# Cross attention in a decoder layer: the loop's round holds four steps in place of two

## The chip, the cores and the metric

The kernel runs on one core of a Trainium2 chip. The metric is the device time of one execution in microseconds (us). Each of the core's engines (TensorE, called PE in the profile; VectorE, DVE; ScalarE, ACT; GpSimd, POOL; SyncE, SP, which here only issues transfers) runs its own instruction stream, and they meet only through semaphores. The profile prints TensorE's weight loads apart, as PEld. An engine has a sequencer that reads its stream: register arithmetic, waits and branches are done there, and the profile shows them as DVEq, PEldq and so on. The smallest difference that counts here is 0.2% of the time, 1.2 us.

## The reference

A decoder layer over 32 sequences of 128 tokens with 128 features. Three parts follow one another, each added to a stream `x`: a gated slot attention, the cross attention, and a mixture of experts. The change is in the cross attention alone:

```
h   = layernorm(x[b])                                  # 128 x 128
q,k,v = h @ Wq.T + bq, ctx[b] @ Wk.T + bk, ctx[b] @ Wv.T + bv
for each of 16 heads (8 features each):
    s = q_h @ k_h.T / sqrt(8) + attn_mask + spatial_bias[b, head] + directional_bias
    o_h = softmax(s) @ v_h
x[b] += concat(o_h) @ Wo.T + bo
```

The bias of one sequence is 16 x 128 x 128 floats, 1 MB, and is read from memory for each sequence. It is passed both as spatial and as directional bias, which is why the kernel works with half scores and a factor of two (`scale=-2.0` in the minimum).

## The kernel before

The stream `X` stays in SBUF as 32 tiles of 128 x 128. Every part is a software pipeline written out by hand. The cross attention's unit is a *step*, numbered n. In step n an engine does a share of the work of five neighbouring sequences: the layer norm of sequence n+3 (DVE L1034, L1039, L1044, POOL L1111, L1114), the query and key projections of n+2, the scores of n+1 (PE L873, then DVE L1026, which adds the bias, writes `c_P` and keeps each row's minimum in `c_min`), the exponentials and the transposes of n (ACT L954, PE L907, DVE L1062), and the value mix, denominators and output projection of n-1 (PE L920, DVE L1057, PE L896 and L897, DVE L1066). Buffers alternate by n mod 2, so code is written for a pair of steps.

The order of the work on an engine is the order in which the Python functions `x_tensor`, `x_scalar`, `x_vector` and `x_pool` issue it. There is no scheduler. On DVE a step begins with the mask of sequence n+2 (`masks`, L1051, output `c_cm`) and the statistics (L1034), goes on with four groups of four L1026 with copies (L1062) between them, and ends with L1057, L1062, L1066, L1072 and L1044. POOL builds `c_bias` (L1121, 4.6 us each) from the transferred bias and `c_cm`, and separates the heads' keys (L1126). SP's stream (`x_loads`, L1143 onwards) has a loop of its own over the transfers: it waits at L1153 until POOL has used up a buffer, and then issues the next 1 MB in two halves.

Which steps are in the loop: each of the four compute engines runs steps -3 to 1 written out with constants (`x_peeled`, mixed with the last ticks of the slot attention), then the loop `x_loop` (L1138), then steps 28 to 32 written out, mixed with the first ticks of the experts. The loop counts m from 1 to 13 and does steps 2m and 2m+1, thus steps 2 to 27 in 13 rounds. In the loop m is in a register. So each wait for a count such as `4 * n + 4`, and each address that depends on n, takes an instruction or two of register arithmetic in the sequencer ahead of it (they show as ALU_OP or, where two are packed together, FUSED_REGOPS). In steps that are written out these are constants.

```
with engine.Fori(1, B // 2 - 2, 1) as m:      # B = 32
    step(m, 0, True, True, True, True, True)
    step(m, 1, True, True, True, True, True)
```

Of the kernel before, what the change touches and what calls it, by code (L numbers as in the profile page):

```python
# [15 lines left out]
B, T, D = 32, 128, 128  # L16
# [34 lines left out]
def decoder(nc, x, ctx_in, fside, amask, kmask, g_wq, g_wk, g_wv, g_wf, g_norm, g_wo,  # L51
# [6 lines left out]
    with stack:  # L58
# [182 lines left out]
        def setup_identity(pool):  # L241
            fill(pool, (minus_half, -0.5), (minus_one, -1.0), (slot_eps, GK * EPS), (eps_tile, EPS), (ident, 0.0))
            keep(pool, ident, ALU.not_equal, 0, [[-1, 128]], 1, other=1.0)
            pool.sem_inc(s_ident, 1)
# [511 lines left out]
        def gsa_rstd(pool, p):  # L756
            need(pool, G["aggr"], 2 * (p + 1))
            need(pool, G["rstd"], p)
            need(pool, G["neg"], p)
            nc.gpsimd.tensor_tensor(lower[:, 0:2], meanvar[:, 0:2, 0], minus_one[:, 0:2], ALU.mult).then_inc(G["lower"], 1)  # L760
            nc.gpsimd.tensor_tensor(vareps[:, 0:2], meanvar[:, 0:2, 1], eps_tile[:, 0:2], ALU.add).then_inc(G["vareps"], 1)
            need(pool, G["lower"], p + 1)
            need(pool, G["vareps"], p + 1)
            need(pool, G["xn"], p)
            nc.gpsimd.tensor_tensor(rstd[:, 0:2], vareps[:, 0:2], minus_half[:, 0:2], ALU.pow).then_inc(G["rstd"], 1)
            need(pool, G["rstd"], p + 1)
            nc.gpsimd.tensor_tensor(neg_mean[:, 0:2], lower[:, 0:2], rstd[:, 0:2], ALU.mult).then_inc(G["neg"], 1)
# [368 lines left out]
            step(n // 2, n % 2, *(0 <= n + k < B for k in (3, 2, 1, 0, -1)), parts)  # L1136

        def x_loop(engine, step):  # L1138
            with engine.Fori(1, B // 2 - 2, 1) as m:
                step(m, 0, True, True, True, True, True)  # L1140
                step(m, 1, True, True, True, True, True)

        def x_loads(sp):  # L1143

# [366 lines left out]
        @blk.sync  # L1511
        def _(sp):
            setup_sync(sp)
            x_loads(sp)
            f_stores(sp)

        @blk.gpsimd
        def _(pool):
            gsa = lambda *a: gsa_pool(pool, *a)
            cross = lambda *a: x_pool(pool, *a)  # L1520
            experts = lambda *a: f_pool(pool, *a)
            setup_identity(pool)
            gsa_rstd(pool, 0)
            setup_slot_masks(pool)
            gsa_peeled(gsa, 0)
            setup_lora(pool)
            setup_constants(pool)
            for t in range(1, 6):
                gsa_peeled(gsa, t)
            gsa_loop(pool, gsa)  # L1530
            for t in range(PAIRS - 2, PAIRS + 1):
                gsa_peeled(gsa, t)
            pool.wait_ge(G["xn"], PAIRS)
            x_peeled(cross, -3)
            gsa_peeled(gsa, PAIRS + 1)
            pool.wait_ge(s_xw, XW)
            pool.wait_ge(s_wcopy, 6)
            pool.wait_ge(s_dconst, 5)
            x_peeled(cross, -2)
            gsa_peeled(gsa, PAIRS + 2)  # L1540
            x_peeled(cross, -1)
            gsa_peeled(gsa, PAIRS + 3)
            for n in range(0, 2):
                x_peeled(cross, n)
            x_loop(pool, cross)
            for n in range(B - 4, B - 2):
                x_peeled(cross, n)
            pool.wait_ge(C["xn"], B)
            f_peeled(experts, -1)
            x_peeled(cross, B - 2)  # L1550
            f_peeled(experts, 0, (0,))
            x_peeled(cross, B - 1, (0,))
            f_peeled(experts, 0, (1,))
            x_peeled(cross, B - 1, (1,))
            f_peeled(experts, 0, (2, 3))
            x_peeled(cross, B)
            f_peeled(experts, 1)
            f_loop(pool, experts)
            for t in range(GROUPS - 2, GROUPS + 1):
                f_peeled(experts, t)  # L1560

        @blk.scalar
        def _(act):
            gsa = lambda *a: gsa_scalar(act, *a)
            cross = lambda *a: x_scalar(act, *a)
            experts = lambda *a: f_scalar(act, *a)
            setup_loads(act)
            nc.scalar.preload_act_table_set("natural_log_exp_and_others")
            gsa_normalise(act, 0)
            for t in range(0, 2):  # L1570
                gsa_peeled(gsa, t)
            act.wait_ge(s_const, 1)
            for t in range(2, 6):
                gsa_peeled(gsa, t)
            gsa_loop(act, gsa)
            for t in range(PAIRS - 2, PAIRS + 1):
                gsa_peeled(gsa, t)
            act.wait_ge(s_dconst, 5)
            act.wait_ge(s_xw, XW)
            x_peeled(cross, -3)  # L1580
            gsa_peeled(gsa, PAIRS + 1)
            x_peeled(cross, -2)
            gsa_peeled(gsa, PAIRS + 2)
            x_peeled(cross, -1)
            gsa_peeled(gsa, PAIRS + 3)
            for n in range(0, 2):
                x_peeled(cross, n)
            x_loop(act, cross)
            for n in range(B - 4, B - 2):
                x_peeled(cross, n)  # L1590
            act.wait_ge(s_small, SMALL)
            act.wait_ge(G["x1"], PAIRS)
            f_peeled(experts, -1)
            x_peeled(cross, B - 2)
            f_peeled(experts, 0, (0,))
            x_peeled(cross, B - 1, (0,))
            f_peeled(experts, 0, (1,))
            x_peeled(cross, B - 1, (1,))
            f_peeled(experts, 0, (2, 3))
            x_peeled(cross, B)  # L1600
            f_peeled(experts, 1)
            f_loop(act, experts)
            for t in range(GROUPS - 2, GROUPS + 1):
                f_peeled(experts, t)

        @blk.vector
        def _(dve):
            gsa = lambda *a: gsa_vector(dve, *a)
            cross = lambda *a: x_vector(dve, *a)
            experts = lambda *a: f_vector(dve, *a)  # L1610
            dve.wait_ge(s_x[0], 16)
            gsa_stats(dve, 0)
            dve.wait_ge(s_x[1], 16)
            gsa(0, 0, False, False, False, False, False, True)
            setup_vector_0(dve)
            gsa(0, 0, True, False, False, False, False, False)
            dve.wait_ge(s_masks, 1)
            dve.wait_ge(s_x[2], 16)
            gsa(1, 1, False, True, False, False, False, True)
            setup_vector_1(dve)  # L1620
            gsa(1, 1, True, False, False, False, False, False)
            setup_vector_2(dve)
            gsa_peeled(gsa, 2)
            dve.wait_ge(s_x[3], 16)
            gsa_peeled(gsa, 3)
            dve.wait_ge(s_x[4], 16)
            dve.wait_ge(s_x[5], 16)
            for t in range(4, 6):
                gsa_peeled(gsa, t)
            gsa_loop(dve, gsa)  # L1630
            for t in range(PAIRS - 2, PAIRS + 1):
                gsa_peeled(gsa, t)
            dve.wait_ge(G["xn"], PAIRS)
            dve.wait_ge(G["x1"], 2)
            x_peeled(cross, -3)
            gsa_peeled(gsa, PAIRS + 1)
            dve.wait_ge(s_km, 16)
            x_peeled(cross, -2)
            gsa_peeled(gsa, PAIRS + 2)
            x_peeled(cross, -1)  # L1640
            gsa_peeled(gsa, PAIRS + 3)
            dve.wait_ge(G["x1"], PAIRS)
            for n in range(0, 2):
                x_peeled(cross, n)
            x_loop(dve, cross)
            for n in range(B - 4, B - 2):
                x_peeled(cross, n)
            dve.wait_ge(C["xn"], B)
            dve.wait_ge(C["x2"], 2 * GROUP)
            f_peeled(experts, -1)  # L1650
            x_peeled(cross, B - 2)
            f_peeled(experts, 0, (0,))
            x_peeled(cross, B - 1, (0,))
            f_peeled(experts, 0, (1,))
            x_peeled(cross, B - 1, (1,))
            f_peeled(experts, 0, (3,))
            f_peeled(experts, 0, (2,))
            x_peeled(cross, B)
            dve.wait_ge(C["x2"], B)
            f_peeled(experts, 1)  # L1660
            f_loop(dve, experts)
            for t in range(GROUPS - 2, GROUPS + 1):
                f_peeled(experts, t)

        @blk.tensor
        def _(pe):
# [31 lines left out]
            for n in range(0, 2):  # L1698
                x_peeled(cross, n)
            x_loop(pe, cross)  # L1700
            for n in range(B - 4, B - 2):
                x_peeled(cross, n)
            f_peeled(experts, -1)
            x_peeled(cross, B - 2)
# [36 lines left out]
```

## Time and profile before

| | us |
|---|---|
| median of 3 runs (606.97 to 607.69) | 607.34 |
| the profiled execution | 606.25 |
| its span, first to last instruction | 604.5 |
| PE busy over the span | 541.3 (90%) |
| DVE busy | 483.6 (80%) |
| ACT busy | 398.9 (66%) |
| POOL busy | 355.8 (59%) |

The profiled execution's own time is 1.7 us longer than its span, and 1.1 us shorter than the median. In the page's forty slices the cross attention is the stretch in which the DMA engines move 150 GB/s, from about 200 to 440 us. The loop itself runs from about 240 to 430 us. How to read the rows further down: a timeline row is the start, the duration, engine, line, operation and names, and in square brackets the idle time of the engine just ahead of it and who ended it. "issue" there means that the engine waited for its own sequencer, and for nobody else. A vector instruction's end overlaps the start of the next by some 0.08 us, so distances are best taken from start to start.

### The profile page before, as it was taken

Reading aid. Unit: us, or ns where it says so; the run is one execution under the profiler, and the core shown is the slowest. Engines: PE = TensorE matmul, PEld = TensorE weight load, DVE = VectorE, ACT = ScalarE, POOL = GpSimd, SP = SyncE. Lnnn points to the kernel's source line nnn. Section 1 sums busy time; section 2 is a strip of 40 time slices with the busy share of each in tenths; the row PEclk is TensorE's granted clock in tenths of the full one; section 3 lists DMA queues with packets and bytes.
Section 4 is the critical chain, followed back from the end, with each engine's and each line's share of the span. In section 5 each row is a group of like instructions: output and inputs, shape, how many; then the busy total and the mean of one; then the engine's idle time right before and its main releaser. Section 6 shows DMA issues by size and latency. Waiting matters only on the chain.

```text
span 604.5 us, 17398 instructions
## 1 busy us (share of the span) xinstructions
PE 541.3 (90%) x5328; PEld 414.4 (69%) x5328; DVE 483.6 (80%) x1945; ACT 398.9 (66%) x1033; POOL 355.8 (59%) x362
## 2 busy tenths in 40 slices
PE   4689999999998578999999999999988899999986
PEld 3466777777776436777777777776767678778864
DVE  2577887888876449999999999999987788888872
ACT  2768878788774238999999999999964333333221
POOL 6235455554554667888888888888842333334430
PEclk9899999999998759999999999999987999999999
DMA  5920000000000175888988888888700000000000
GB/s 153 243 33 1 1 2 0 0 0 0 2 0 2 28 120 109 155 153 154 155 154 153 153 151 147 147 148 152 140 2 2 1 18 20 18 17 17 18 19 17
DMA packets 84423, 42.40 MB, mean 70 GB/s; under 512 B 4378, under 2 KB 84132, under 8 KB 84388
## 3 DMA queue, kind: packets, MB, share of 16 engines
q1 hardware_dynamic: 83234, 41.63, 37.5%
q10 hardware_dynamic: 1154, 0.33, 0.2%
q8 instruction: 18, 0.29, 0.2%
q14 instruction: 17, 0.14, 0.1%
HBM read 39.86 MB, written 2.10 MB: 69 GB/s over the span
## 4 chain that ended last, share of the span: by engine, by line
PE 43%; DVE 12%; issue 5%; POOL 3%; ACT 2%; DVEq 1%; ACTq 0%; POOLq 0%
PE banks L1227 10%; DVE c_P L1026 6%; PE banks L907 6%; PE banks L873 5%; PE banks L920 5%; PE banks L1251 5%; PE banks L896 3%; PE banks L886 2%; POOL c_bias L1121 2%; DVE c_min L1026 1%; DVE shared L1062 1%; ACT shared L1284 1%; PE banks L897 1%; PE banks L1214 1%; PE banks L1221 1%
## 5 line engine op out<-in xcount | busy, mean ns | idle before, releaser
L1121 POOL TENSOR_TENSOR c_bias<-c_fside,c_cm 128x2048 f32<-128x2048 f32 x32 | 146.2, 4569 | 30.6 <-DVE c_cm L1051 19.3
L954 ACT ACTIVATE c_P<-c_P,c_min 128x128 f32<-128x128 f32 x512 | 156.7, 391 | 2.6 <-DVE c_min L1026 2.4
L1026 DVE CUSTOM_DVE_ANT_0 c_P<-banks,c_bias 128x128 f32<-128x128 f32 x512 | 116.4, 284 | 5.7 <-issue 3.1
L907 PE MATMUL banks<-ident,c_P 128*128 128x128 f32 x512 | 76.1, 282 | 5.8 <-DVE shared L1062 5.1
L907 PEld LDWEIGHTS banks<-ident,c_P 128*128 128x128 f32 x512 | 58.9, 144 | 31.9 <-issue 27.2
L1062 DVE COPY shared<-banks 128x512 f32<-128x512 f32 x96 | 65.7, 685 | 0.0
L1227 PE MATMUL banks<-um,lb_s 128*128 128x512 f32 x192 | 55.8, 406 | 2.7 <-ACT shared L1284 1.9
L1463 POOL TENSOR_TENSOR xs<-shared,xs 128x512 fp32r<-128x512 f32 x8 | 10.8, 1348 | 67.0 <-ACT xs L1294 67.0
L1284 ACT ACTIVATE shared<-banks,bi_col 128x512 f32<-128x512 f32 x32 | 22.0, 688 | 38.5 <-PE banks L1227 38.5
L1227 PEld LDWEIGHTS banks<-um,lb_s 128*128 128x128 f32 x192 | 34.2, 188 | 19.0 <-ACT shared L1284 12.5
L1026 DVE DVE_READ_ACCUMULATOR2_ANT c_min<- 128x1 f32 x512 | 42.8, 84 | 0.0
L794 POOL TENSOR_TENSOR shared<-shared 128x512 f32<-128x512 f32 x16 | 20.4, 1276 | 37.2 <-ACT shared L585 37.2
L873 PE MATMUL banks<-shared,c_q 32*128 32x512 f32 x256 | 38.4, 670 | 1.0 <-DVE X L727 0.5
L453 PEld LDWEIGHTS banks<-shared 128*128 128x128 f32 x256 | 29.8, 191 | 11.9 <-DVE shared L680 11.9
L920 PE MATMUL banks<-shared,c_vpad 128*32 128x128 f32 x1024 | 34.6, 276 | 0.0
L1126 POOL TENSOR_TENSOR shared<-c_k,k_mask 128x512 f32<-128x512 f32 x32 | 33.2, 1039 | 1.6 <-ACT c_k L971 1.6
L920 PE MATMUL banks<-shared,c_ones 128*32 128x128 f32 x1024 | 33.8, 273 | 0.0
L1289 ACT COPY shared<-banks 128x512 f32<-128x512 f32 x8 | 4.7, 587 | 42.5 <-PE banks L1201 42.5
L453 PE MATMUL banks<-shared 128*128 128x64 f32 x256 | 31.9, 278 | 0.8 <-DVE shared L680 0.8
L1413 DVE SCALAR_TENSOR_TENSOR shared<-banks,neg_bi,shared 128x512 f32<-128x512 f32 x32 | 23.5, 749 | 11.2 <-PE banks L1227 10.7
L1251 PE MATMUL banks<-woT,shared 128*128 128x128 f32 x256 | 30.7, 278 | 1.9 <-DVE shared L1413 1.9
L1251 PEld LDWEIGHTS banks<-woT,shared 128*128 128x128 f32 x256 | 29.2, 192 | 3.9 <-DVE shared L1413 3.9
(195 smaller groups left out, 1309.1 us busy)
## 6 DMA issues: line engine op xcount, KB each, us to landing
c_fside<-in_fside_Bx16xSxS_dram SPq DMA_DIRECT2D x64, 512.0 KB, 7.1
c_ctx<-in_ctx_dram SPq DMA_DIRECT2D x32, 64.0 KB, 5.2
out_dram<-shared SPq DMA_DIRECT2D x8, 256.0 KB, 2.3
X<-in_x_dram SPq DMA_DIRECT2D x3, 512.0 KB, 5.4
kmask_sb<-in_mask_BxS_bf_dram SPq DMA_DIRECT2D x1, 512.0 KB, 7.2
X<-in_x_dram SPq DMA_DIRECT2D x2, 128.0 KB, 3.0
c_P<-in_L_ffn_wi_dram SPq DMA_DIRECT2D x1, 256.0 KB
c_P<-in_L_ffn_lora_B_dram SPq DMA_DIRECT2D x1, 256.0 KB
```

Source lines behind the costliest of these rows:

```text
L453: last = nc.tensor.matmul(bank(4)[:, 256 * b + GM * h:256 * b + GM * h + GM], Am[:, 4 * (h // 2) + 2 * b + h % 2, :], sp_[:, q, b, GM * h: ...
L873: nc.tensor.matmul(bank(SCORE_BANKS[i]), qx[rows, o, :], kbd[rows, o, :, :].rearrange("p j s -> p (j s)"), start=True, stop=True).then_inc ...
L907: last = nc.tensor.transpose(bank(2 + i % 2)[:, 128 * j:128 * j + 128], P[:, q, XG * i + j, :], ident[:])
L920: last = nc.tensor.matmul(bank(7)[32 * i:32 * i + 32, 128 * w:128 * w + 128], block, PTs[:, o, i, 128 * j:128 * j + 128], start=(j == 0), ...
L954: last = nc.scalar.activation(P[:, par, h, :], P[:, par, h, :], ACT.Exp, bias=mn[:, par, h:h + 1], scale=-1.0)
L1026: last = nc.vector.tensor_tensor_reduce(out=P[:, o, h, :], in0=bank(SCORE_BANKS[i])[:, 128 * j:128 * j + 128], in1=fm[:, o, h, :], scale=- ...
L1062: nc.vector.tensor_copy(PTs[:, q, i, :], bank(2 + i % 2)).then_inc(C["ptD"], 1)
L1121: nc.gpsimd.tensor_tensor(fm[:, q, :, :], fs[:, q, :, :], bc(cm[:], XH), ALU.add).then_inc(C["fm"], 1)
L1126: nc.gpsimd.tensor_tensor(kbd[:, q, :, :], bc(kx[:], XG), inner(k_mask[:], 128), ALU.mult).then_inc(C["kbd"], 1)
L1227: last = nc.tensor.matmul(out, weight[:, a, :], moving[:, b, :], start=start and k == 0, stop=stop and k == len(PASSES) - 1, **also)
L1251: last = nc.tensor.matmul(bank(7)[:, 128 * b:128 * b + 128], hT[:, c, 128 * b:128 * b + 128], woT[:, c, :], start=(c == 0), stop=(c == FC ...
L1284: nc.scalar.activation(r1[:, c, :], bank(2 + c % 2), ACT.Relu, bias=bi_col[:, c:c + 1]).then_inc(M["r1"], 1)
```

## The change

The loop counts in twos, from 1 to 11, and its round does four steps: 2m, 2m+1, 2(m+1), 2(m+1)+1. That is six rounds, steps 2 to 25. Steps 26 and 27 are written out with constants like 28 and 29, on each of the four engines. SP's loop over the transfers stays as it is. What a step computes, its order inside, its buffers and its waits stay as they are.

```diff
         def x_loop(engine, step):
-            with engine.Fori(1, B // 2 - 2, 1) as m:
-                step(m, 0, True, True, True, True, True)
-                step(m, 1, True, True, True, True, True)
+            with engine.Fori(1, B // 2 - 3, 2) as m:
+                for k in range(2):
+                    step(m + k, 0, True, True, True, True, True)
+                    step(m + k, 1, True, True, True, True, True)
...
             x_loop(dve, cross)
-            for n in range(B - 4, B - 2):
+            for n in range(B - 6, B - 2):
                 x_peeled(cross, n)
```

The last edit stands likewise in the streams of POOL, ACT and PE.

Before, the first step of a round on DVE stands like this, from the last instruction ahead of the loop. `ISA` at L1139, L1051, L1034 and L35 is packed register arithmetic (FUSED_REGOPS in the trace), REGISTER_ALU a single such operation.

```order
L1044 TENSOR_SCALAR c_xn<-X,meanvar,rstd 128x128
L1139 UNCONDITIONAL_BRANCH
L1139 ISA
L1051 ISA
L1051 SCALAR_TENSOR_TENSOR c_cm<-kmask_sb,half_mask 128x128
L35 REGISTER_ALU
L1034 ISA
L1034 BN_STATS stats<-X 128x6
L35 ISA
```

The loop's branch comes back to the `ISA` at L1139, which every round passes. After the change, the third step of a round on DVE follows the second one so:

```order
L1072 COPY c_vpad<-banks 128x16x8
L1044 TENSOR_SCALAR c_xn<-X,meanvar,rstd 128x128
L35 ISA
L1051 ISA
L1051 SCALAR_TENSOR_TENSOR c_cm<-kmask_sb,half_mask 128x128
L35 REGISTER_ALU
L1034 ISA
L1034 BN_STATS stats<-X 128x6
L35 ISA
L42 REGISTER_ALU
```

The register instructions of a round's first step are all still there; the REGISTER_ALU and the branch at L1139 between the steps are not. The loop's end on DVE, in the kernel before:

```order
L1066 ISA
L1066 TENSOR_TENSOR X<-banks,X 128x128
L1072 COPY c_vpad<-banks 128x16x8
L1044 TENSOR_SCALAR c_xn<-X,meanvar,rstd 128x128
L1139 REGISTER_ALU
L1139 COMPARE_AND_BRANCH
L1051 SCALAR_TENSOR_TENSOR c_cm<-kmask_sb,half_mask 128x128
L1034 BN_STATS stats<-X 128x6
L1026 ISA c_P,c_min<-banks,c_bias 128x128
```

These rows stand there after the change too, but what follows the branch is step 26, where it was step 28.

## Rows read from the trace of the kernel before

**Rows 1.** Windows of whole stages: length, each engine's busy us (instructions), clock, DMA.
```profile
core 0: us, PE busy (x) PEld busy (x) DVE busy (x) ACT busy (x) POOL busy (x), PEclk, DMA share, GB/s
254.08:429.33 175.25, 166.13 (x2401) 125.82 (x2400) 162.85 (x1008) 158.70 (x529) 150.35 (x96) 1.00 0.88 153
```

**Rows 2.** Windows of single steps, from one step's first score on DVE to the next.
```profile
255.90:263.01 7.11, 6.54 (x99) 4.86 (x97) 6.71 (x42) 6.60 (x22) 6.26 (x5) 1.00 0.86 139
263.01:270.52 7.51, 7.32 (x106) 5.64 (x105) 6.86 (x42) 6.64 (x22) 6.26 (x5) 1.00 0.90 164
409.09:416.58 7.49, 7.30 (x106) 5.61 (x105) 6.86 (x42) 6.63 (x22) 6.26 (x5) 1.00 0.94 173
416.58:423.70 7.12, 6.55 (x99) 4.87 (x97) 6.72 (x42) 6.60 (x22) 6.28 (x5) 1.00 0.84 139
423.70:430.75 7.05, 6.86 (x102) 5.21 (x101) 6.68 (x43) 6.38 (x22) 6.31 (x5) 1.00 0.88 154
```

**Rows 3.** Timeline of DVE at a change of step inside a round, then at a branch.
```profile
262.15 0.34 DVE L1044 TENSOR_SCALAR c_xn<-X,meanvar,rstd 128x128 f32 x1
262.40 0.28 DVE L1051 SCALAR_TENSOR_TENSOR c_cm<-kmask_sb,half_mask 128x128 f32<-128x128 f32 x1
262.63 0.30 DVE L1034 BATCH_NORM_STATS2 stats<-X 128x6 f32 x1
...
269.26 0.34 DVE L1044 TENSOR_SCALAR c_xn<-X,meanvar,rstd 128x128 f32 x1
269.85 0.29 DVE L1051 SCALAR_TENSOR_TENSOR c_cm<-kmask_sb,half_mask 128x128 f32<-128x128 f32 x1 [0.24 <-issue]
270.14 0.29 DVE L1034 BATCH_NORM_STATS2 stats<-X 128x6 f32 x1
270.52 0.29 DVE L1026 CUSTOM_DVE_ANT_0 c_P<-banks,c_bias 128x128 f32<-128x128 f32 x1
```

**Rows 4.** Who waited for whom on DVE and on POOL, 254.08 to 429.33 us.
```profile
DVE X L1066 <- PE banks L897: 7.6, 24, 0.3
DVE c_cm L1051 <- issue: 2.8, 12, 0.3
...
POOL c_bias L1121 <- DVE c_cm L1051: 13.9, 12, 1.2
POOL c_bias L1121 <- PE banks L873: 9.2, 12, 0.8
```

**Rows 5.** Timeline of PE at the end of a 7.11 and of a 7.5 us step.
```profile
268.00 0.49 PE L896 MATMUL banks<-x_bias,ident 128*128 128x128 f32 x2
...
275.50 0.49 PE L896 MATMUL banks<-x_bias,ident 128*128 128x128 f32 x2 [0.37 <-DVE shared L1057]
```

**Rows 6.** The loop's own line, L1139: ns min/median/max, first and last start.
```profile
L1139 PEldq COMPARE_BRANCH  x13: 76/207/230, 253.5 to 428.8; - x13
L1139 DVEq FUSED_REGOPS  x13: 63/63/77, 240.4 to 415.7; - x13
L1139 DVEq ALU_OP  x13: 40/40/40, 254.6 to 430.0; - x13
L1139 DVEq COMPARE_BRANCH  x13: 50/56/63, 254.7 to 430.0; - x13
```

**Rows 7.** Timeline of SP's issues and POOL's use, then the transfers' time to landing.
```profile
267.61 1.40 SPq L1153 DMA_DIRECT2D c_fside<-in_fside_Bx16xSxS_dram  x2
...
277.49 4.58 POOL L1121 TENSOR_TENSOR c_bias<-c_fside,c_cm 128x2048 f32<-128x2048 f32 x1 [0.76 <-PE banks L873]
...
DMA to landing us min/median/max: 5.4/6.5/7.6
```

**Rows 8.** DMA queues, 225 to 260 us, then 260 to 430 us.
```profile
q1 hardware_dynamic: 9517, 4.77, 78.6%
q8 instruction: 3, 0.05, 0.7%
q14 instruction: 3, 0.02, 0.3%
...
q1 hardware_dynamic: 51370, 25.73, 86.9%
```

**Rows 9.** The page's DMA issues: size and median us to landing.
```profile
c_ctx<-in_ctx_dram SPq DMA_DIRECT2D x32, 64.0 KB, 5.2
out_dram<-shared SPq DMA_DIRECT2D x8, 256.0 KB, 2.3
```

More of the change, by code:

```diff
@@ L1588, in _ @@
             x_loop(act, cross)
-            for n in range(B - 4, B - 2):
+            for n in range(B - 6, B - 2):
                 x_peeled(cross, n)
@@ L1645, in _ @@
             x_loop(dve, cross)
-            for n in range(B - 4, B - 2):
+            for n in range(B - 6, B - 2):
                 x_peeled(cross, n)
@@ L1700, in _ @@
             x_loop(pe, cross)
-            for n in range(B - 4, B - 2):
+            for n in range(B - 6, B - 2):
                 x_peeled(cross, n)
```

## The prediction

> **What bounds the kernel now.** I read the windows of the cross attention first. In a stretch of 24 steps inside the loop, DVE is busy for 162.9 us, PE for 166.1, ACT for 158.7 and POOL for 150.4 of 175.25 us, the DMA engines for 88%, at a granted clock of 1.00 [rows 1]. Four engines above 85% mean that one chain runs round through all of them with little slack, so a busy share says little and the length of a single step says all. Cut into steps, the stretch has two lengths in strict turn: 7.11 and 7.50 us, from the first round to the last, while DVE does 42 vector instructions in each. The third length, 7.05 us, is that of a step written out with constants [rows 2]. (PE's counts, 99 and 106, swing because the window cuts its stream at other places.)
>
> The timeline says where the long step gets its length. Inside a round L1051 starts 0.25 us after L1044 (262.15 to 262.40). At the branch it starts 0.59 us after (269.26 to 269.85), of which 0.24 is idle time that only the sequencer ended, and the next instruction, L1034, comes 0.29 instead of 0.23 us behind. That makes 0.34 + 0.06 = 0.40 us, against 7.50 - 7.11 = 0.39 for the whole step [rows 2, 3]. The list of waits agrees: DVE waits for "issue" at L1051 twelve times in 24 steps, once in each round, and for nobody else but PE at L1066, 0.32 us each, in every step alike. POOL waits in each step, so it has slack of 0.77 to 1.16 us [rows 4].
>
> PE tells how much of this can come back. In a long step it waits 0.37 us at L896 for DVE's L1057, and in a short one it doesn't wait there at all [rows 5]. So in a short step PE and DVE are both full, and 7.11 us is the floor of the step with register arithmetic. PE's own branch takes up to 0.23 us in its sequencer [rows 6], but its wait at L896 shows that it is DVE's lateness that lengthens the step.
>
> **The change part by part.**
>
> Seven branches fewer. The branch was passed at the end of 13 rounds and is passed at the end of 6. Of the 13, twelve lead back, each into a step of 7.50 us (n = 4, 6 ... 26), and one leads out. After the change five lead back (n = 6, 10, 14, 18, 22), one leads out.
>
> Six of the steps, n = 4, 8, 12, 16, 20 and 24, become the third of a round. What goes from between the steps is the addition and the branch at L1139. What stays is the packed arithmetic ahead of L1051, as the listing of the change shows: it takes an `ISA` at L35 where the one at L1139 stood. So not all of the 0.39 must go. I work it out from DVE's sequencer. Ahead of L1051 there remain two packed operations; the one at L1139 lasts 0.063 us [rows 6], and with the distance between two sequencer instructions I take 0.1 us each. If the sequencer starts on them when L1044 goes out, as it does inside a round, they end 0.2 us later, and L1051 can start 0.25 us after L1044 as before. The arithmetic between L1051 and L1034 stays: 0.06 us. The step's cost over a short one is thus 0.06 and not 0.40: a saving of 0.34, call it 0.33. The end above is 0.39, where the 0.06 too lies beside PE's work. The end below is the branch's own 0.056 us plus 0.040 for the addition [rows 6], 0.10 in all, if the rest of the 0.40 were register work. I take 0.33, near the upper end, because 0.24 us of idle time stand at L1051 at the branch and none at L1051 in the middle of a round, where there is an operation ahead of it too [rows 3]. 6 x 0.33 = 2.0 us; ends 6 x 0.10 = 0.6 and 6 x 0.39 = 2.3.
>
> Two steps move out of the loop. Step 26 followed a branch back at 7.49 us; it now follows the branch out, and what that costs is measured at step 28: 7.05 us [rows 2]. Saving 0.44. Step 27 goes from 7.11 to 7.05, saving 0.06 [rows 2]. Together 0.5 us. Steps 28 and 29 are as they were.
>
> The entry into the loop, the slot attention ahead of it and the experts behind it have the same instructions as before. SP's stream is not moved past anything. It issues a transfer when POOL has used up a buffer, so it runs at the pace of the steps. Is there room? The two halves of a sequence's bias are issued from 267.61 on, the second at most 0.8 us later. At most 7.6 us after its issue it is there, so at 276.0, and POOL uses it at 277.49 [rows 7]: 1.5 us of slack. A pair of steps gets shorter by 0.39 us at most, and the slack becomes 1.1 us. The engines of the DMA are busy for 0.88 of 7.3 us per step, thus 6.4 us [rows 1], and the step stays above 7.0. I cost the transfers at nothing; without that cover a step would come down to their pace and no further.
>
> Sum: 2.0 + 0.5 = 2.5 us off the profiled execution's 606.25, which makes 603.75. That execution ran 1.1 us below the median of the runs, 607.34, and the difference lies outside the steps changed here. So the time forecast is 607.34 - 2.5 = 604.8 us, 0.4% less. Its own range, from the ends 0.6 and 2.3 for the six steps and with 0.4 for the spread of medians, is 604.1 to 606.6.
>
> [...]
>
> **The rivals.**
>
> B, slower: the round has become too long for what an engine keeps of its code. Instructions come by DMA in blocks, of about 16 KB on one queue and 8 KB or less on the other. In the 35 us around the loop's entry three blocks each arrive; from 260 to 430 us, in more than eleven rounds, none does [rows 8]. So a round of two steps stays resident, about 400 matmul and load instructions on PE (2401 + 2400 in 24 steps, rows 1). No stretch of this kernel shows that one of 800 does. If it doesn't, the block with the round's start is fetched again at each branch back, and the engine stands still meanwhile. The price is that of a transfer under the bias traffic: 5.2 us for the 64 KB of `c_ctx`, 2.3 us for a store issued outside that traffic [rows 9], 3.7 in the middle. Five branches back at 3.7 are 18.5 us, less the 2.5 gained: 623.3 us (616.3 to 630.8). It decides as soon as one stall is over 0.5 us (2.5 / 5). For it: both PE and DVE double their rounds, and the loss would hit the engines without slack. Against it: the present round shows no trace of a limit nearby. [...] Chance 0.16.
>
> C, no change to be measured: the third step keeps its length. The sequencer would then be late for its register work (longer expressions for 2(m+1) than for 2m), and what goes is only the branch itself. For it: the `ISA` at L35 and L1051 stand there as before. Against it: the 0.24 us idle at the branch are more than the two of them can explain. Six steps at 0.10 and the two moved out, 0.5: a gain of 1.1 us, 606.2. Nearly the same comes out if DVE gains 0.33 and PE, full in every short step, passes on only part of it. Chance 0.13.
>
> A is the forecast, chance 0.71.
>
> **How the numbers follow.** 0.2% is 1.2 us, so C falls within it, A outside it except at the low end of its gains. Faster 0.70, same 0.14, slower 0.16. The range runs from 603.9 (A's best with the spread) to 607.4, which takes in C and leaves B out.
>
> **What would show it.** In the profile after, the windows of single steps must read 7.5 only at n = 6, 10, 14, 18 and 22, and 7.11 to 7.17 at n = 4, 8 and so on; 7.4 there is C. "issue" at L1051 must appear five times at 0.24 us and not twelve, and PE's wait of 0.37 at L896 as often. Step 26 must read 7.05. Instruction packets must be absent between the second round and the loop's end; if they come with every round, and an engine idles for microseconds at "issue" behind the branch, it is B. POOL must still wait for DVE and PE at L1121, never for a DMA; if it waits for `c_fside`, the 1.5 us of slack was misread. The forecast fails also if the stretch behind step 29 becomes longer, since nothing in it is changed.

## The result

| | median, us | runs | lowest to highest |
|---|---|---|---|
| before | 607.70 | 10 | 606.38 to 609.66 |
| after | 605.65 | 10 | 603.40 to 606.72 |

The ratio after to before is 0.9959, with a 95% interval from 0.9944 to 0.9974. That is 0.41% less, or 2.5 us; the medians themselves are 2.05 us apart. The forecast was 2.5 us less, 604.8 us, and the median is 605.65: 0.85 us above it and inside the stated range of 603.9 to 607.4. That the ratio gives the same 2.5 us is partly luck, as its interval runs from 1.6 to 3.4 us.

The profiled execution of the changed kernel took 605.81 us with a span of 604.1, only 0.4 us less than that of before. The part that was changed says more. From the first score of step 2 to that of step 29 (27 step lengths) it took 196.52 us before and takes 194.11 now. First the whole stretch of before, then of after:

```profile
241.28:437.80 196.52, 186.37 (x2698) 141.04 (x2696) 182.79 (x1134) 178.35 (x594) 169.25 (x109) 1.00 0.87 151
```

```profile
242.50:436.61 194.11, 186.46 (x2698) 141.05 (x2697) 182.22 (x1134) 178.29 (x594) 169.34 (x109) 1.00 0.88 154
```

The windows print, after the length, the busy time and count of PE, PEld, DVE, ACT and POOL, then TensorE's granted clock, the DMA share and GB/s. The counts are the same but for one weight load, and the busy times nearly so; 2.41 us of waiting are gone. The profiled executions differ by 2 us elsewhere: step 2 begins at 241.28 before and at 242.50 after, and what follows step 29 takes 166.7 and 167.5 us. Over the further runs below in which that code is the same but for its place in the stream, step 2 begins anywhere from 240.8 to 242.7 (the two shifted kernels aside, which begin with extra instructions), and what follows step 29 takes from 165.3 to 169.1. So a single profile can't carry a verdict on 2 us of this kernel, but the stretch can. "The stretch" below is always this one.

The windows of single steps, after, to be set beside [rows 2]:

```profile
249.61:256.74 7.13, 6.93 (x103) 5.25 (x102) 6.73 (x43) 6.46 (x22) 6.21 (x5) 1.00 0.89 154
256.74:263.91 7.17, 6.92 (x102) 5.23 (x101) 6.77 (x42) 6.64 (x23) 6.33 (x5) 1.00 0.94 166
263.91:271.42 7.51, 7.32 (x106) 5.63 (x105) 6.86 (x43) 6.74 (x23) 6.25 (x5) 1.00 0.93 167
408.44:415.49 7.05, 6.86 (x102) 5.21 (x101) 6.68 (x43) 6.48 (x23) 6.31 (x5) 1.00 0.91 156
415.49:422.53 7.04, 6.88 (x102) 5.24 (x101) 6.75 (x43) 6.59 (x23) 6.30 (x5) 1.00 0.91 161
```

They end at the first score of steps 4, 5, 6, 26 and 27, and each is called by the step at whose first score it ends. Step 4, once 7.51 us, is down to 7.13, and so are 8, 12, 16, 20 and 24 (7.12 or 7.13). Step 5, once 7.11, is up to 7.17, like 9, 13 and so on (7.18). Step 6 is still 7.51, and 26 and 27 are down to 7.05 and 7.04.

DVE and POOL after, their waits (who waited for whom: us in all, times, longest), DVE's from 255.28 to 427 us, POOL's from 249.61 to 422.53:

```profile
DVE X L1066 <- PE banks L897: 7.5, 24, 0.3
DVE c_cm L1051 <- issue: 1.1, 5, 0.2
...
POOL c_bias L1121 <- PE banks L873: 15.6, 20, 0.8
POOL c_bias L1121 <- DVE c_cm L1051: 5.8, 5, 1.2
```

Twelve waits for "issue" at L1051 were there [rows 4], and five are left, one for each branch back. POOL's long waits for DVE at L1121 went from twelve to five with them. It never waits for a transfer. PE late in the windows of step 4 and of step 5, after, where [rows 5] show 0.37 us at L896 in every second step:

```profile
254.59 0.49 PE L896 MATMUL banks<-x_bias,ident 128*128 128x128 f32 x2
...
261.27 0.46 PE L892 MATMUL banks<-x_wT,c_xcT 128*128 128x128 f32 x2 [0.21 <-ACT c_q L965]
261.72 0.49 PE L896 MATMUL banks<-x_bias,ident 128*128 128x128 f32 x2
```

The chain of work that ended last, over the same microseconds (start, length, what), leaves PE at 257.24 and comes back to it at 261.27. Between the two it runs through ScalarE alone, with short gaps at "issue":

```profile
257.34 0.05 ACT c_xcT L960
257.61 2.04 ACT c_P L954 x7
...
260.87 0.27 ACT c_q L965
261.14 0.14 issue
261.27 0.46 PE banks L892 x2
```

### The profile page after: what moved, and what is told of

It is laid out like the page before. It is cut to its first block, busy times and chain, and to the rows that moved or that the text cites. A ratio compares the mean times of both kernels' runs of the same rounds, so it can differ in the third digit from the quotient of the medians.

```text
span 604.1 us, 17291 instructions
## 1 busy us (share of the span) xinstructions
PE 542.7 (90%) x5328; PEld 416.1 (69%) x5328; DVE 482.7 (80%) x1945; ACT 398.6 (66%) x1033; POOL 355.7 (59%) x362
## 4 chain that ended last, share of the span: by engine, by line
PE 50%; DVE 17%; issue 16%; ACT 7%; POOL 7%; DVEq 0%; ACTq 0%; POOLq 0%
PE banks L873 6%; PE banks L907 6%; PE banks L920 5%; PE banks L453 5%; ACT c_P L954 4%; PE banks L1228 4%; DVE c_P L1026 3%; DVE shared L714 3%; PE banks L1252 3%; PE banks L896 3%; PE banks L417 2%; PE banks L444 2%; PE banks L499 2%; PE banks L886 2%; DVE banks L687 2%
## 5 line engine op out<-in xcount | busy, mean ns | idle before, releaser
L1121 POOL TENSOR_TENSOR c_bias<-c_fside,c_cm 128x2048 f32<-128x2048 f32 x32 | 146.2, 4568 | 27.5 <-PE banks L873 16.9
L954 ACT ACTIVATE c_P<-c_P,c_min 128x128 f32<-128x128 f32 x512 | 156.7, 391 | 2.9 <-DVE c_min L1026 2.9
L907 PEld LDWEIGHTS banks<-ident,c_P 128*128 128x128 f32 x512 | 59.3, 144 | 30.0 <-issue 23.2
L907 PE MATMUL banks<-ident,c_P 128*128 128x128 f32 x512 | 76.0, 282 | 3.7 <-DVE shared L1062 3.7
L1464 POOL TENSOR_TENSOR xs<-shared,xs 128x512 fp32r<-128x512 f32 x8 | 10.7, 1337 | 69.9 <-ACT xs L1295 69.9
L1414 DVE SCALAR_TENSOR_TENSOR shared<-banks,neg_bi,shared 128x512 f32<-128x512 f32 x32 | 23.5, 749 | 11.0 <-PE banks L1228 10.7
```

The costliest lines, as they stand in the source:

```text
L907: last = nc.tensor.transpose(bank(2 + i % 2)[:, 128 * j:128 * j + 128], P[:, q, XG * i + j, :], ident[:])
L954: last = nc.scalar.activation(P[:, par, h, :], P[:, par, h, :], ACT.Exp, bias=mn[:, par, h:h + 1], scale=-1.0)
L1121: nc.gpsimd.tensor_tensor(fm[:, q, :, :], fs[:, q, :, :], bc(cm[:], XH), ALU.add).then_inc(C["fm"], 1)
L1414: nc.vector.scalar_tensor_tensor(hT[:, c, :], bank(2 + c % 2), neg_bi[:, c:c + 1], r1[:, c, :], ALU.max, ALU.add).then_inc(M["h"], 1)
```

## The experiments

All times in one batch stand beside runs of the kernel before on the same chip. The numbers of the stretch come from each run's profile.

### VectorE alone, and the other three alone

Each engine has its own loop, and they meet only by counts. So the round can be made longer on one engine and left on the others. The cuts of code here and below are set against the changed kernel and shortened; in this pair GpSimd and ScalarE go with TensorE.

```diff
-        def x_loop(engine, step):
+        def x_loop(engine, step, four):
...
-            x_loop(dve, cross)
-            for n in range(B - 6, B - 2):
+            x_loop(dve, cross, True)      # the other run: False, and B - 4
+            for n in range(B - 6, B - 2):
...
-            x_loop(pe, cross)
-            for n in range(B - 6, B - 2):
+            x_loop(pe, cross, False)      # the other run: True, and B - 6
+            for n in range(B - 4, B - 2):
```

> Only VectorE takes rounds of four steps and the two extra written-out steps; TensorE, ScalarE and GpSimd keep rounds of two. Theory D (the late engine is VectorE, whose sequencer can't prepare the next step across its branch): the step windows on VectorE are those of the full change, 7.12 at n = 4, 8, ... and 7.5 only at n = 6, 10, 14, 18, 22; the stretch from the first score of step 2 to that of step 29 takes 194.1 us as in the full change (196.5 before), give or take 0.3, and the time is 2.0 to 2.5 us below before. Theory P (TensorE's own branch, 0.2 us in its sequencer, matters as much): that stretch gives back half or less, 195.3 us or more, and the time is at most 1.2 us below before.

> The other half: TensorE, ScalarE and GpSimd take rounds of four, VectorE keeps its 13 rounds of two. Theory D: VectorE still pays its twelve branches back, steps stay at 7.5 and 7.11 in turn, the stretch of steps 2 to 29 takes 196.2 to 196.5 us and the time is that of before within 0.4 us. Theory P: the stretch comes down by 1 us or more, and the 7.5 us steps shorten at n = 4, 8, 12.

Measured: VectorE alone, ratio 0.9963 (0.9946 to 0.9980), stretch 194.22 us. The others alone, ratio 0.9997 (0.9982 to 1.0013), stretch 196.64 us. The list of waits on DVE in the first run, then in the second, both from 255 to 427 us:

```profile
DVE c_cm L1051 <- issue: 1.1, 5, 0.2
```

```profile
DVE c_cm L1051 <- issue: 2.8, 12, 0.3
```

The whole gain comes from one engine's stream. TensorE is busy for 95% of the stretch, and still its branches cost nothing: with them halved and VectorE's kept, the 7.5 us steps stayed at 7.48 to 7.52. Theory P is out.

### The written-out steps alone

```diff
-            with engine.Fori(1, B // 2 - 3, 2) as m:
-                for k in range(2):
-                    step(m + k, 0, True, True, True, True, True)
-                    step(m + k, 1, True, True, True, True, True)
+            with engine.Fori(1, B // 2 - 3, 1) as m:
+                step(m, 0, True, True, True, True, True)
+                step(m, 1, True, True, True, True, True)
```

> Rounds of two steps, but steps 26 and 27 are written out on all four engines (12 rounds). Theory D, with the sum of the prediction: step 26 falls from 7.50 to 7.05 and step 27 from 7.11 to 7.05, the stretch of steps 2 to 29 from 196.5 to 196.0 us, the time by 0.5 us. The rival, that the written-out steps are where most of the gain lies: 1.2 us or more.

Measured: stretch 195.96 us, 0.56 less than before. Steps 26 and 27 take 7.04 each. The ratio, 0.9980 (0.9958 to 1.0001), is too coarse for a half microsecond. The part for the steps moved out is what the sum had; the six changed pairs are left with 2.41 - 0.56 = 1.85 us.

### Longer rounds

```diff
-            with engine.Fori(1, B // 2 - 3, 2) as m:
-                for k in range(2):
+            with engine.Fori(1, 10, 4) as m:       # eight steps; six: Fori(1, 11, 3), range(3)
+                for k in range(4):
```

> Three rounds of eight steps in place of six of four, same written-out steps: two branches back instead of five. TensorE's round is some 1720 instructions, VectorE's some 560. Theory D: three more branches at about 0.31 us each: the stretch of steps 2 to 29 takes 193.2 us (194.1 with rounds of four), the time is 0.9 us below the full change. Rival R (a round must fit into what an engine keeps of its code, and eight steps no longer do): blocks of instructions arrive in every round, an engine stands still behind each branch back for 2 us or more, and the stretch gets longer than 197 us.

Measured: ratio 1.0307 (1.0276 to 1.0339), stretch 212.31 us. Theory D alone failed, and rival R is what happens. The timeline, TensorE and then VectorE behind the first branch back:

```profile
301.42 2.09 PE L873 MATMUL banks<-shared,c_q 32*128 32x512 f32 x8 [4.64 <-issue]
...
305.26 0.29 DVE L1051 SCALAR_TENSOR_TENSOR c_cm<-kmask_sb,half_mask 128x128 f32<-128x128 f32 x1 [7.59 <-issue]
```

The idle time at L1051 was 0.24 us at a branch [rows 3]. Here it is 7.59, and only the sequencer ended it. The DMA queues say what it waited for. Eight steps per round, 270 to 430 us:

```profile
q1 hardware_dynamic: 43715, 21.90, 78.1%
q8 instruction: 21, 0.34, 1.1%
q14 instruction: 16, 0.13, 0.3%
```

Blocks of instructions come in throughout the loop on both queues: 16 KB each on q8, 8 KB each on q14. In the changed kernel none does once a round is in, 272 to 418 us:

```profile
q1 hardware_dynamic: 45072, 22.58, 88.9%
```

> Four rounds of six steps (three branches back), same written-out steps as in the full change. TensorE's round is some 1290 instructions and VectorE's some 420, between four steps (860 and 280, no stall) and eight (1720 and 560, stalls of about 9 us at each branch back). Theory R, limit above six steps: the stretch of steps 2 to 29 takes 193.5 us, two branches back at 0.31 us less than with four, and no block of instructions arrives between the second round and the loop's end. Limit below six steps: blocks arrive in each round, and with three branches back at 4 to 9 us the stretch takes 205 to 220 us.

Measured: ratio 1.0366 (1.0339 to 1.0394), stretch 218.35 us. Six steps stall too, and with three branches back instead of two it is worse than eight. But only one of the queues is at work, from 285 to 425 us:

```profile
q1 hardware_dynamic: 35530, 17.80, 73.5%
q14 instruction: 14, 0.11, 0.3%
```

and VectorE waits for its sequencer at L1051, three times up to 7.1 us:

```profile
DVE c_cm L1051 <- issue: 19.5, 3, 7.1
```

The two limits are different ones. Two runs take the engines apart; as before the others keep rounds of four.

> VectorE alone takes rounds of eight steps, TensorE, ScalarE and GpSimd rounds of four. With eight on all engines a branch back cost some 9 us. Theory V (VectorE's round of 560 instructions is the one that doesn't stay): stalls at n = 10 and 18 of 5 to 9 us each, stretch of steps 2 to 29 204 to 212 us, blocks on the queue of the smaller blocks in each round, none on TensorE's. Theory T (TensorE's 1720 are too many, VectorE would be fine): no stall, 193.2 to 194.2 us.

> TensorE alone takes rounds of eight steps, the others rounds of four. Theory V: no stall, the stretch of steps 2 to 29 takes 194.1 us as in the full change. Theory T: blocks on TensorE's queue in each round, stalls at n = 10 and 18 of 5 to 9 us each, 204 to 212 us. If both this and the run with eight steps on VectorE alone stall, either engine's code is over its limit by itself.

Measured: VectorE alone 1.0255 (1.0207 to 1.0303), stretch 211.10 us, 12 blocks on q14 between 285 and 425 us and none on q8. TensorE alone 1.0316 (1.0278 to 1.0355), stretch 215.57 us, 18 blocks on q8 and none on q14. So q8 brings TensorE's code and q14 here VectorE's, and either engine is over its limit by itself with eight steps. TensorE's stalls are dearer than expected: 10.7 us each, (215.57 - 194.11) / 2, where I expected 5 to 9. In instructions, VectorE's limit lies between 282 and 422 and TensorE's between 1292 and 1722.

### What the limit counts

For VectorE I counted instructions in the built stream and compared with the arrival of blocks in the traces: a block comes each time the count passes 64 plus a multiple of 128 for the first time (in the run with all the loops written out, counted in its trace, the block starts within 1.1 us of the mark at 11 of 21 marks, 1.2 to 3.6 us behind it at nine, all of them under the bias traffic, and 1.6 us ahead of it at one). VectorE's loop begins at instruction 450, two behind such a mark (448). A round of 142 touches two blocks, of 282 three (up to 732, 28 behind the mark at 704), of 422 four, of 562 five. On TensorE the blocks are 256 long (with every step of the cross attention written out its stream has 9745 instructions, and 38 blocks come on q8 over the whole program), and the rounds of two, four, six and eight steps touch three, five, six and eight of them. If blocks count, moving the loop along must make the harmless round of 282 stall.

```diff
+            for _ in range(110):                   # the control: 90
+                dve.sem_inc(s_passed, 1)
             dve.wait_ge(s_x[0], 16)
             gsa_stats(dve, 0)
```

> The full change (rounds of four) with 110 semaphore increments on VectorE ahead of its first work, which nobody waits for. They cost some 5 to 10 us at the start at most, and they move VectorE's loop by 110 instructions: its round of 282, which so far starts just behind the start of a block of 128 and touches three blocks, now touches four. The windows of steps in the loop are what counts. Theory B3 (VectorE keeps no more than three whole blocks for a branch back, so it is the blocks touched that decide, not the length): blocks come in every round and each of the five branches back costs 7 to 15 us; the stretch of steps 2 to 29 takes 230 to 270 us. Theory N (the number of instructions decides, somewhere between 282 and 422): nothing changes, 194.1 us.

> The control to the run shifted by 110: 90 increments, so that VectorE's round ends 10 instructions short of the fourth block. Both theories: the stretch of steps 2 to 29 takes 194.1 us, give or take 0.3, with no block arriving between the second round and the loop's end. If it stalls like the other one, the increments themselves or the distance from the start are at fault and theory B3 falls.

Measured: with 110, ratio 1.0936 (1.0910 to 1.0962), stretch 244.46 us. With 90, stretch 194.27 us, and no block from 285 to 420 us; the increments cost 6.2 us at the start (step 2 begins at 248.69 instead of 242.50). Its ratio to the kernel before is 1.0070 (1.0052 to 1.0089), the 6.2 us less the gain of the change. VectorE's waits for its sequencer at L1051, shifted by 110 (275 to 460 us), then by 90 (275 to 420 us):

```profile
DVE c_cm L1051 <- issue: 35.9, 5, 7.7
```

```profile
DVE c_cm L1051 <- issue: 1.2, 5, 0.3
```

Twenty increments that nobody waits for, over 200 us ahead of the loop, decide over 50 us. With 110 each of the five branches back costs (244.46 - 194.11) / 5 = 10.1 us. From one branch back to the next, five blocks come on q14 (21 from 285 to 460 us), one more than the round touches; likewise six per round with eight steps on VectorE, which touch five, and nine on q8 with eight steps on TensorE, which touch eight. Theory B3 holds for VectorE: three blocks may be in a round, four may not. The number of instructions in the round doesn't decide.

The same for TensorE: rounds of six there, with 12 increments ahead of its first work, touch seven blocks.

> TensorE alone takes rounds of six steps (1290 instructions), the others rounds of four, and 12 semaphore increments ahead of TensorE's first work move its loop so that the round touches seven blocks of 256 instructions instead of six. Six blocks did not stall (run with rounds of six, none of its fetches in the loop were TensorE's), eight did. Theory S (a store of eight blocks, of which one is for the block fetched ahead: seven may be in a round): no stall, the stretch of steps 2 to 29 takes 194.1 us, no block on TensorE's queue after the second round. Otherwise, if six blocks are the limit: blocks on TensorE's queue in each round, three branches back at 8 to 11 us each, 218 to 227 us.

Measured: ratio 0.9958 (0.9941 to 0.9976), stretch 194.09 us. The DMA queues from 285 to 410 us:

```profile
q1 hardware_dynamic: 38752, 19.42, 89.4%
```

No block of code. So eight blocks don't stay, six do (the run with rounds of six on every engine), and by the count seven do too. That last one rests on the count alone: it puts the round's end only some five instructions into the seventh block, and the trace has no sign of its own that the block was entered. In all, 23 blocks came on q8, as many as in the run with rounds of six. That TensorE makes four rounds while VectorE makes six, and is no faster for it, is the first experiment once more.

### No loop at all

```diff
-            with engine.Fori(1, B // 2 - 3, 2) as m:
-                for k in range(2):
-                    step(m + k, 0, True, True, True, True, True)
-                    step(m + k, 1, True, True, True, True, True)
+            for n in range(2, B - 6):
+                x_peeled(step, n)
```

> No loop in the cross attention on the four compute engines: steps 2 to 25 are written out with constants like the rest. Theory D (what lengthens a step is the branch and the register arithmetic in the sequencers; straight code costs nothing as its blocks come ahead of time): every step takes 7.05 us, the stretch of steps 2 to 29 190.2 us (194.1 with rounds of four), step 2 itself 7.1 instead of 7.7; the time is 4.5 us below the full change, 7 us below before. Rival F (straight code must come in by DMA at 16 KB per 8.5 us on TensorE beside the bias traffic, and comes late): idle time at issue of a microsecond and more in many steps, no gain over the full change or a loss.

Measured: median 599.85 us, ratio 0.9877 (0.9850 to 0.9903), which makes 7.5 us less than before. The stretch takes 190.28 us, and step 2, which no longer follows an entry into a loop, 7.03 instead of 7.70. A step in the middle, and the waits of TensorE from 250 to 420 us:

```profile
300.00:307.03 7.03, 6.88 (x101) 5.24 (x101) 6.67 (x43) 6.63 (x23) 6.27 (x5) 1.00 0.92 162
...
PE banks L907 <- issue: 0.4, 1, 0.4
PE banks L892 <- ACT c_q L965: 0.2, 1, 0.2
```

Straight code does come in by DMA all the time (20 blocks on q8 and 18 on q14 from 250 to 420 us; 38 and 33 over the whole program, 18 and 17 before), and TensorE waited once for its sequencer: 0.4 us at L907, where step 24 took 7.39. That a late block caused this is likely, not shown. Rival F is out. This kernel beats both.

> As the kernel with all cross attention steps written out, and the loops of the slot attention (four rounds) and of the experts (two rounds) written out as well on the compute engines. Theory D: four more branches and the register arithmetic of 12 ticks go; where VectorE or TensorE is full there, each branch is worth up to 0.4 us: 0.5 to 2 us below the kernel with the cross attention written out. Rival: in those parts engines wait for each other long enough to hide the sequencers' work, and nothing changes within 0.5 us.

Measured: median 600.43 us, ratio 0.9884 (0.9864 to 0.9904) against 0.9877 (0.9850 to 0.9903). No difference that these runs can tell, but the two intervals together leave room for a gain of up to 1.6 us, so the rival is favoured and not shown. Which waits would hide the branches of the other two parts I did not follow up. Here too TensorE waited for its sequencer once in the stretch, 0.2 us, where step 5 took 7.27.

## Why the prediction was right, and where not

- **What bounds the step.** Right. The rows with "issue" at L1051 named the engine, and VectorE alone reproduces the gain (194.22 against 194.11 us).
- **The third step.** Forecast 0.33 us less; it is 0.36 to 0.38 (from 7.48 to 7.51 down to 7.12 or 7.13). The 0.06 for the arithmetic ahead of L1034 isn't to be seen there.
- **The fourth step.** The step of the sum that missed: I left it at 7.11, calling that the floor because PE and DVE are both full, and it takes 7.17 or 7.18, 0.06 more. The rows of TensorE after show no wait for DVE any more at L896 in either step, and 0.21 us for ACT at L892 in the fourth. That wait stood in every second step before too, ahead of the 0.37 us for DVE, which covered it. With VectorE on time it is on the path: the chain above goes from PE through ScalarE's work on L954 to L965 and back to PE, and it does the same at steps 9, 13 and 17. So ScalarE sets the fourth step, which the prediction didn't have; this is read from the chain, and no run isolates it. The pair gives back 0.31 us, not 0.33: 6 x 0.31 = 1.86, where the sum had 2.0, and the runs have 1.85.
- **The steps moved out.** 0.56 us in the run that does them alone; the sum had 0.5.
- **The transfers.** Right: nobody waits for `c_fside`, even at 7.03 us per step and a DMA share of 0.92.
- **Rival B.** It didn't occur at four steps. By the count VectorE's round of 282 touches a fourth block from 25 of 128 places in the stream (0.20), so 0.16 was near, though not worked out so. "The present round shows no trace of a limit nearby" was a poor argument, as this limit showed nothing until it was passed: no block came from 285 to 420 us with the loop shifted by 90 instructions, and 21 came on q14 from 285 to 460 us with 110. VectorE's third block was its last: by the count, another 101 to 125 instructions anywhere ahead of the loop, and this change would have been a loss of 50 us (110 were measured; from 126 on the round would begin in the next block and touch three again). That it went well was luck as far as the place in the stream goes. The mechanism was as told. The price was mis-sized: I took 3.7 us for a branch back, and it costs 8 to 11 us: (218.35 - 193.5) / 3 = 8.3 with rounds of six (193.5 is the estimate for the stretch without stalls), 10.1 in the shifted kernel, (215.57 - 194.11) / 2 = 10.7 for TensorE. The transfer itself is not what is dear: in the shifted kernel the first block starts on its queue 4.0 to 5.6 us behind the branch, and its packet takes 0.73 us at most. What holds it back until then stays open. Two more things in the rows go with the price, whose shares I didn't part: TensorE's granted clock is 0.88 over the stretch instead of 1.00, since behind each of the five branches back, after an idle time that was 5.57 us the first time, it is at 0.50 and not at 1.00 for 10 to 14 us. And the blocks of a round are all fetched anew, not the first alone: 21 on q14 from 285 to 460 us in the shifted kernel, a span with four branches back and what was left of a fifth.

The shifted kernel's stretch, to be set beside the two at the top (the clock is the third number from the end):

```profile
249.01:493.47 244.46, 202.23 (x2701) 151.45 (x2700) 182.97 (x1134) 179.04 (x595) 169.24 (x109) 0.88 0.71 123
```

- **Rival C.** Out, by step windows of 7.12 or 7.13.
- **The stretch behind step 29.** I had said that the forecast fails if it becomes longer. It did, from 166.7 to 167.5 us, but runs with the same code there lie between 165.3 and 169.1. The sign was too sharp for a single profile and shows nothing either way.
- **The branch's own time.** The branch instruction's own 56 ns [rows 6] is not what a branch back costs: VectorE stands idle for 0.24 us behind it [rows 3], and the six that only went from between steps gave 0.31 us each.
- **How much code stays.** On TensorE rounds that touch five and six blocks of 16 KB stay, on VectorE three of 8 KB, thus 24 KB, do; eight and four don't. The store of eight blocks with one kept for the block ahead, theory S, was my estimate and is not shown. It fits that by the count seven blocks stay and eight don't on TensorE, as a store of four would fit three and four on VectorE, and the one block more per stalled round speaks for it; the runs don't show the reason itself.

## What to carry to other kernels

In a chain where an engine is full, look at the start-to-start distance across its loop's branch. If the idle time there is put down to "issue", lengthening the round of that engine's loop alone brought the gain here. Before that, count the blocks of code that the round touches, from where it lies in the stream and not from its length, since one too many costs over twenty times what a branch did (8 to 11 us against 0.37). Where the steps can be written out altogether, that was better than any round here: 7.03 us per step against 7.11 to 7.51.

## What the runs showed of the hardware

- Where VectorE is full, a branch back costs 0.37 us from step to step although the instruction takes 0.056.
- Code arrives in blocks of 8 KB on VectorE and 16 KB on TensorE, once each in straight code. A round that touches three blocks on VectorE or six on TensorE (seven by the count alone) isn't fetched again; one of four or of eight is, at 8 to 11 us for each branch back, under the bias traffic of this kernel.
- 110 semaphore increments far ahead of a loop moved it by less than a block and made the kernel 9.4% slower than before, 90 made it 0.7% slower.
- With straight code under a DMA share of 0.92, TensorE waited for its sequencer once in 27 steps, for 0.4 us.
